# Three of four tile one-hots of the second sort on ScalarE, one on VectorE

## What was changed

In the groups of the second sort (`pieces == 2`), ScalarE makes the tile one-hots of `u` = 1, 2 and 3 and VectorE that of `u` = 0. In the groups of the first sort (`pieces == NP`) it stays at two and two. The scratch tile `away` gets a third buffer, and the counts that TensorE waits for follow.

```diff
-        away = [wk(4480 + k * 208, 208).bitcast(F16) for k in range(2)]
+        away = [wk(4480 + k * 208, 208).bitcast(F16) for k in range(3)]
...
             def sort_group(j, pieces, at, first=False, last=False):
                 for u in range(4):
                     pe.wait_ge(oh_ready, j * 4 + (u + 1))
-                    if u >= 2:
+                    if pieces == NP and u >= 2:
                         pe.wait_ge(toh_ok, j * 2 + (u - 1))
+                    if pieces == 2 and u >= 1:
+                        pe.wait_ge(toh_ok, j * 3 + (u - KG))
...
-            def far_tiles(j, group, tiles):
-                for u in (2, 3):
+            def far_tiles(j, group, tiles, us):
+                for u in us:
                     act.wait_ge(oh_used[u], LEAD + group)
-                    step.done(act.activation(away[u - 2], iota_tile[:, :], ACT.Abs, scale=-1.0,
+                    step.done(act.activation(away[u - 1], iota_tile[:, :], ACT.Abs, scale=-1.0,
                                              bias=tiles[:, ds(j * 4 + u, 1)]))
                     step.settle()
-                    act.activation(tile_oh[u], away[u - 2], ACT.Relu, scale=-1.0, bias=ones[:, 0:1]).then_inc(toh_ok, 1)
+                    act.activation(tile_oh[u], away[u - 1], ACT.Relu, scale=-1.0, bias=ones[:, 0:1]).then_inc(toh_ok, 1)
...
             with act.Fori(0, EC // 4) as j:
-                step.enter(j, 2)
-                far_tiles(j, j + KG, tile_f)
+                step.enter(j, 3)
+                far_tiles(j, j + KG, tile_f, (1, 2, 3))
...
                     dve.wait_ge(oh_used[u], LEAD + group)
-                    if u < 2:
+                    if u < (2 if pieces == NP else 1):
                         dve.tensor_scalar(tile_oh[u], iota_tile[:, :], tiles[:, ds(c, 1)], None, ALU.is_equal)
```

More of the change, by code:

```diff
@@ L1183, in _ @@
             act.wait_ge(places_ok, 1)
-            def far_tiles(j, group, tiles):
-                for u in (2, 3):
+            def far_tiles(j, group, tiles, us):
+                for u in us:
                     act.wait_ge(oh_used[u], LEAD + group)
-                    step.done(act.activation(away[u - 2], iota_tile[:, :], ACT.Abs, scale=-1.0,
+                    step.done(act.activation(away[u - 1], iota_tile[:, :], ACT.Abs, scale=-1.0,
                                              bias=tiles[:, ds(j * 4 + u, 1)]))
                     step.settle()
-                    act.activation(tile_oh[u], away[u - 2], ACT.Relu, scale=-1.0, bias=ones[:, 0:1]).then_inc(toh_ok, 1)
+                    act.activation(tile_oh[u], away[u - 1], ACT.Relu, scale=-1.0, bias=ones[:, 0:1]).then_inc(toh_ok, 1)
             with act.Fori(0, KG) as j:
                 step.enter(j, 2)
-                far_tiles(j, j, tile0_f)
+                far_tiles(j, j, tile0_f, (2, 3))
             step.leave(KG)
             with act.Fori(0, EC // 4) as j:
-                step.enter(j, 2)
-                far_tiles(j, j + KG, tile_f)
+                step.enter(j, 3)
+                far_tiles(j, j + KG, tile_f, (1, 2, 3))
             step.leave(EC // 4)
```

## What the kernel has to compute

```python
x = x + _L0_gnn_ref(_layernorm(x, axis=-1), L0_gnn_weight, src, dst, edge_type_8, edge_weight)
...
msg = h[edge_src] * edge_norm[:, None]
seg = edge_rel * N + edge_dst
agg = jax.ops.segment_sum(msg, seg, num_segments=R * N)
...
out = jnp.einsum('rnbi,rbio->nbo', agg, W)
```

```python
row, col = (edge[0], edge[1])
...
out_h = jax.ops.segment_sum(msg, row, num_segments=n)
```

## Baseline

| | before |
|---|---|
| median time | 3015.55 us |
| profiled execution | 3017.89 us |
| its span | 3016.2 us |
| mean granted clock of TensorE | 0.852 |
| VectorE busy, 500 to 900 us | 83.04, 84.72, 83.20, 84.77 of each 100 us |
| ScalarE busy, the same | 42.07, 44.78, 43.58, 44.22 |
| TensorE busy, the same | 68.18, 73.86, 68.08, 73.74 |
| GpSimd busy, the same | 70.71, 65.82, 70.74, 65.58 |

### Its profile

The page is one execution under the profiler, slowest core; times in us unless marked ns, Lnnn a source line. Parts: engine busy times, 40 slices in busy tenths (PEclk is TensorE's granted clock), DMA queues, the critical chain, the costliest instruction groups (busy, mean ns, idle before and its releaser), DMA issues.

```text
span 3016.2 us, 47763 instructions
## 1 busy us (share of the span) xinstructions
PE 2256.9 (75%) x12729; PEld 1526.2 (51%) x12730; DVE 1899.2 (63%) x4295; ACT 1046.4 (35%) x2055; POOL 1412.5 (47%) x1533
## 2 busy tenths in 40 slices
PE   0098977676776333999078886888888889999998
PEld 0044433333333232666056664656666557777776
DVE  4989988888888771444529998777777642212212
ACT  0076644444444201222066663111111133433433
POOL 1377757667667233000648886777777700000000
PEclk9999989999999656999575555888888889999999
DMA  2065014533333203221521111333333400000000
GB/s 64 0 237 213 1 46 145 163 97 97 91 93 97 33 34 104 63 62 55 170 75 47 47 46 40 99 102 101 101 102 103 96 3 9 0 9 9 0 9 8
DMA packets 119189, 216.50 MB, mean 72 GB/s; under 512 B 31050, under 2 KB 79840, under 8 KB 115680
## 3 DMA queue, kind: packets, MB, share of 16 engines
q0 software_dynamic: 51904, 123.31, 15.3%
q1 hardware_dynamic: 67232, 92.62, 9.3%
HBM read 160.58 MB, written 55.26 MB: 72 GB/s over the span
## 4 chain that ended last, share of the span: by engine, by line
PE 32%; POOL 24%; DVE 22%; issue 14%; DVEq 4%; DMA 3%; ACT 1%; SPq 1%; ACTq 0%; POOLq 0%
POOL arena L603 13%; PE banks L924 12%; PE banks L952 6%; DVE work L1540 5%; POOL arena L651 5%; DVE X L1661 4%; PE banks L877 4%; PE banks L862 3%; DVE work L1539 2%; POOL routed_nodes L636 2%; DVE work L1648 2%; POOL arena L661 2%; PE banks L766 1%; DMA work<-routed_outputs,place_x 1%; DVE work L1492 1%
## 5 line engine op out<-in xcount | busy, mean ns | idle before, releaser
L603 POOL DMA_INDIRECT work<-relation_table,idx x416 | 397.9, 956 | 189.3 <-issue 136.0
L603 POOL DMA_INDIRECT arena<-gat_table,idx x416 | 415.9, 1000 | 146.0 <-issue 126.0
L779 PE MATMUL banks<-work 128*128 128x416 f16 x1624 | 357.1, 358 | 164.8 <-DVE work L1540 153.4
L1073 PE MATMUL banks<-arena 128*128 128x260 f32 x832 | 306.2, 496 | 90.9 <-DVE work L2064 89.0
L779 PEld LDWEIGHTS banks<-work 128*128 128x128 f16 x1624 | 127.8, 100 | 386.1 <-DVE work L1540 252.3
L1540 DVE SCALAR_TENSOR_TENSOR work<-banks,early 128x256 f16<-128x256 f32 (+1 forms) x560 | 309.5, 592 | 0.5 <-PE banks L779 0.5
L1924 DVE SCALAR_TENSOR_TENSOR X<-banks,wf,X 128x256 f32 (+1 forms) x200 | 88.9, 480 | 350.0 <-PE banks L952 350.0
L615 POOL DMA_INDIRECT sorted_edges<-early x224 | 225.5, 1007 | 178.5 <-DVE early L1516 107.9
L1188 ACT ACTIVATE work<-iota_tile,early 128x416 f16<-128x416 f16 x280 | 177.4, 634 | 378.2 <-PE banks L779 368.2
L1274 ACT ACTIVATE arena<-banks,bn_t,bn_s 128x320 f32<-128x320 f32 x320 | 196.3, 616 | 312.4 <-PE banks L924 312.2
L1073 PEld LDWEIGHTS banks<-arena 128*128 128x128 f32 x832 | 165.2, 231 | 201.6 <-DVE work L2064 130.4
(11 more groups left out here) (303 smaller groups left out, 3818.7 us busy)
## 6 DMA issues: line engine op xcount, KB each, us to landing
relation_table<-work SPq DMA_DIRECT2D x25, 1024.0 KB, 3.9
work<-column_rows SPq DMA_DIRECT2D x104, 128.0 KB, 2.9
arena<-in_L_ffn_W_dram SPq DMA_DIRECT2D x16, 512.0 KB, 4.7
routed_nodes<-work SPq DMA_DIRECT2D x29, 256.0 KB
work<-routed_nodes SPq DMA_DIRECT2D x58, 128.0 KB, 2.1
routed_outputs<-work SPq DMA_DIRECT2D x58, 128.0 KB, 1.7
work<-relation_table,idx POOLq DMA_INDIRECT x416, 2.8
arena<-gat_table,idx POOLq DMA_INDIRECT x416, 2.8
```

Of the source, the lines that this page charges most:

```text
L603: pool.indirect_dma_start(dest[c][u], None, table, bass.IndirectOffsetOnAxis(ap=idx[:, at:at + 1], axis=0)).then_inc(arrived[c], 16)
L779: mm = pe.matmul(bank[at + f][:, 0:T], slot_oh[u][:, f * P:(f + 1) * P], tile_oh[u], start=(first and u == 0), stop=(last and u == 3))
L1073: pe.matmul(bank[u][:, 0:AGG], S2[b][:, u, :], G2[b][:, u, :], start=True, stop=True).then_inc(acc2_mm[b], 1)
```

## On the chip

New time over old: 0.9951, so close to no change.

The changed kernel takes 3000.73 us (median of five runs, 3000.11 to 3003.23) against 3015.55 us: a ratio of 0.9951, 95% interval [0.9937, 0.9966], 14.8 us less. Run again later it was 3002.58 us against 3019.2 us, 0.9945 [0.9928, 0.9962].

The account below looks back on a forecast made before the run. VectorE was taken to set the pace where the change acts: 98 steps x 0.24 us = 23.5 us, less 1 us for steps set by others, so 3015.5 - 22.5 = 2993 us, between 2988 and 3002.

Parts of the forecast that it names:

- VectorE paces the relation gather, and each of its 98 steps with a sort group shrinks by 0.24 us: Relation gather: VectorE sets the pace; dropping one tile one-hot shortens each step by 0.24 us, 98 steps by 23.5 us.
- 23.5 less 1: Relation gather: 23.5 us saved over 98 steps, less 1 us for steps that TensorE's lower clock or GpSimd sets.
- ScalarE keeps up with three pairs of Abs and Relu in a step of 4.85 us: Relation gather: ScalarE's three pairs take 3.8 us of a 4.85 us step, leaving 1.0 us for loop turn and buffer wait.
- GpSimd doesn't bind, and loses half of its waits: Relation gather: GpSimd's round of 16 gathers, 20 us, fits VectorE's somewhat over 21 us; about half of 46.0 us waiting goes.
- The rest of the kernel only moves ahead: After the sort's last group: the tail of gathers is as long as before, and everything later just starts earlier.

## Review

### Why the prediction was right about the gain and wrong about what follows

The forecast was 2993 us, 2988 to 3002. The time, 3000.73 us, lies in the range and 7.7 us above the likeliest value. The direction and the mechanism of the gain were right; one step failed.

- *VectorE paces the relation gather, and each of its 98 steps with a sort group shrinks by 0.24 us.* Right. The step went from 5.09 to 4.85 us. The stage took 22.0 us less, forecast 23.5 less 1, and as it began 1.5 us earlier the kernel was 23.4 us ahead at its end. With VectorE still making the second one-hot for nobody, ScalarE making three all the same, the kernel took 3021.43 us where the kernel before took 3022.04 (ratio 0.9998 [0.9989, 1.0008]), and that stage 586.9 us against 585.5: the gain is VectorE's time and nothing else. This is the main cause of the measured outcome, 14.8 us less.
- *ScalarE keeps up with three pairs of Abs and Relu in a step of 4.85 us.* Right. It still idled 138.3 us of 450, and TensorE's weight loads waited for it for 3.5 us.
- *GpSimd doesn't bind, and loses half of its waits.* Right in kind: its waits for TensorE in the 450 us fell from 46.0 to 28.7 us, and some were left.
- *The rest of the kernel only moves ahead.* Wrong, and this is the step that failed. The second layer's gather, whose code is the same, took 569.9 us in place of 560.9 us. It gave back 9 of the 23.6 us. Its pace is that of GpSimd's 416 issues of indirect DMAs, 1.25 us each, of which 0.95 us are busy. An issue that starts while VectorE runs a comparison of 128 x 512 with both operands in SBUF, 0.68 us long, is held until 0.82 us after its end, and takes up to 1.46 us. An issue that starts first is not held. In the kernel before, one of the four comparisons of each round began just after an issue (0.03 us in the round looked at), thanks to a pause of 0.2 us in VectorE's loop. The change made VectorE's program 14 instructions shorter, the pause shrank to 0.12 us, the comparison began 0.07 us ahead of the issue, and the twelfth issue of 18 rounds was held, where none was before. That cost 9.0 us; the sixteenth issue, held in 20 rounds in place of 13, cost 2.9 us more, and the others took 2.0 us less. What moved the sixteenth was not tested by itself.

How far this is shown: with the comparison of 128 x 512 replaced by four of 128 x 128 against a scalar, about 0.3 us each, in both kernels, the gather took 541.4 and 541.3 us, and the kernels stood 22.9 us apart, 2999.05 and 2976.18 us. So the collision is all that set them apart there. Whether it was the length of the comparison or its second operand that made it costly was not tested apart; the traces speak for the length, as comparisons against a scalar hold an issue too, until 0.82 us after their end. With 14 idle fills that only put the loop back to its old place in VectorE's program, the changed kernel ran at 0.9916 [0.9899, 0.9932] of the kernel before in place of 0.9951 [0.9937, 0.9966] and, run again, 0.9945 [0.9928, 0.9962], and the long pause came back in 15 of 23 rounds. With two tiny fills in the loop, work added, it took 2992.17 us against 3002.58 us without them, and its second gather 560.5 us against 568.5. What makes the pause itself is open. In each kernel that has it, it stands right before an addition that is instruction 1337 or 1338 of VectorE's program, counted from 0, and behind a short instruction of 0.16 or 0.17 us. The two kernels with four comparisons, whose loop is longer and begins at 1344 and 1330, have it in no round. No run here tells its cause.

The Trainium skill, in "SBUF — State Buffer", section "Who interferes with whom", says that an instruction of VectorE with two inputs in SBUF contends with GpSimd's reads over a shared port, and "Issue order, not op shape, decides who blocks." The traces agree on both: 65 of 75 issues that start during the two-operand comparison are longer than 1.0 us before and 87 of 92 after, while none is beside the additions and products that have one operand in PSUM; and an issue that starts ahead of the comparison goes through, as does one that starts up to 0.02 us behind it. They also show that a second operand in SBUF is not needed for a hold, as the tile one-hots against a scalar held issues of the relation gather.

Could the profile before have told? In part. The 415.9 us of the second gather's issues, a mean of 1000 ns, against 956 ns in the relation gather, held 22 us of stretches, and the 0.2 us pause stood in VectorE's waits. That three of four comparisons collided, two in nearly every round and one in half of them, and that the fourth missed by 0.03 us could be read there. That the change would move it could not, as what sets the pause is not known.

### What to carry to other kernels

When an engine that paces a stage is relieved, sum the instruction starts and not the lengths (0.24 us, not 0.33), and then look at every later stage that is paced by GpSimd's DMA issues beside a busy VectorE: its pace hangs on which of two instructions starts first, and any edit of VectorE's program can tip it, by 9 us here. If the issues of a gather are not all of one length, list what VectorE runs as each begins; here it was one comparison of 0.68 us, and splitting it into four against a scalar was worth 23 us in the kernel before, and by the ratios (0.9845 against 0.9945 and 0.9951) 30 to 32 us in the changed one, more than the change itself brought. When a measured gain is smaller than a sound sum, compare the starts of the stages in both traces before doubting the sum.

### What the runs showed of the hardware that was not expected

- An indirect DMA's issue on GpSimd takes 0.95 us, and up to 1.46 us, before and after the change, beside a two-operand comparison of 0.68 us on VectorE. If it starts 0.06 us or more after the start of the comparison, it does not end sooner than 0.82 us after its end. At 0.02 us or less after the start it is not held, and the comparison takes 0.72 to 0.75 us instead; between the two it goes either way.
- Comparisons against a scalar hold an issue by the same measure and, being shorter, for less: beside a tile one-hot of 0.32 us the longest issue is 1.09 us in any profile, beside a comparison of 128 x 128 in the second gather 1.03 us.
- Additions of 128 x 260 and products of 128 x 1024 with one operand in PSUM never held an issue of the second gather, in 145 starts before (1880 to 2405 us) and 147 after.
- A loop of 108 instructions on VectorE has, in most of its rounds or in none, a pause of 0.2 us where it else idles 0.13 us, by where it lies in the program: with the loop at instruction 1323 in 21, 18 and 15 of 23 rounds in three kernels, with it at 1309 in none of 22, and with it at 1309 and two more instructions inside in 22 of 22, then before another addition.
